# Eight-core LayerNorm, gated scan and routed FFN: three weight sets cast by GpSimd, the scaled U product transposed by DMA

**Trace summary.** One profiled execution on the slowest core, in us unless ns is written; L12 is line 12 of the kernel. 1 busy time (PEld: TensorE's weight loads), 2 busy tenths in 40 slices (PEclk: granted clock), 3 DMA queues, 4 the chain that ended last, 5 costly groups with the idle time before them and its releaser, 6 DMA issues.

```text
span 1408.8 us, 19507 instructions; the slowest of 8 cores (1404.0 to 1408.8 us)
## 1 busy us (share of the span) xinstructions
PE 1350.3 (96%) x6666; PEld 624.6 (44%) x6666; DVE 802.9 (57%) x1387; ACT 344.5 (24%) x712; POOL 60.9 (4%) x73
## 2 busy tenths in 40 slices
PE   2799999999999999999999999999997999999997
PEld 1354444444444444444444444444443444444443
DVE  4656675475547546555754654665464555555555
ACT  4583221212112121211202222121122222222221
POOL 3331000000000000000000000000000000000000
PEclk9899999999999999999999999999999999999999
DMA  9943666319264282551841331143189254454432
GB/s 236 301 93 61 109 105 90 60 26 140 45 91 84 38 118 46 90 75 31 120 86 35 60 61 34 27 90 60 57 280 280 76 176 142 136 150 135 143 106 90
DMA packets 61088, 147.21 MB, mean 104 GB/s; under 512 B 31776, under 2 KB 46272, under 8 KB 48064
## 3 DMA queue, kind: packets, MB, share of 16 engines
q0 software_dynamic: 7248, 59.94, 28.1%
q1 hardware_dynamic: 53120, 79.70, 18.7%
q10 hardware_dynamic: 624, 6.33, 1.4%
HBM read 174.43 MB, written 36.70 MB: 150 GB/s over the span
## 4 chain that ended last, share of the span: by engine, by line
PE 90%; DMA 5%; ACT 3%; DVE 1%; issue 1%; POOL 0%; DVEq 0%; ACTq 0%; SPq 0%; POOLq 0%
PE ps L423 64%; PE ps L594 14%; PE ps L512 4%; PE ps L543 4%; DMA aop<-x 3%; PE ps L413 3%; ACT aop L617 2%; DMA aop<-sg 1%; DMA aop<-wob 1%; PE ps L539 0%; PE ps L400 0%; ACT L605 0%; ACT L643 0%; PE ps L499 0%; ACT sg L643 0%
## 5 line engine op out<-in xcount | busy, mean ns | idle before, releaser
L423 PE MATMUL ps<-aop,wset 128*128 128x512 bf16 x4200 | 906.7, 379 | 0.0
L423 PEld LDWEIGHTS ps<-aop,wset 128*128 128x128 bf16 x4200 | 410.9, 98 | 495.6
L594 PE MATMUL ps<-aop,wset 128*128 128x512 bf16 x896 | 203.8, 379 | 1.2 <-DMA aop<-wob 1.2
L594 PEld LDWEIGHTS ps<-aop,wset 128*128 128x128 bf16 x896 | 87.1, 98 | 103.5 <-issue 1.7
L681 ACT ACTIVATE cu<-ps 128x512 f32<-128x512 f32 x75 | 44.7, 596 | 354.8 <-PE ps L423 343.2
L643 ACT ACTIVATE sg<-ps 128x512 bf16<-128x512 f32 x128 | 74.3, 596 | 162.6 <-DVE ps L895 67.1
L889 DVE TENSOR_TENSOR cu<-ps,cu 128x512 f32<-128x512 f32 x75 | 51.8, 690 | 95.8 <-PE ps L423 89.9
L904 DVE TENSOR_TENSOR ps<-ps,cu 128x512 f32<-128x512 f32 x75 | 52.1, 695 | 77.5 <-PE ps L423 77.5
L895 DVE TENSOR_TENSOR ps<-ps,cu 128x512 f32<-128x512 f32 x75 | 52.4, 699 | 72.6 <-PE ps L423 72.0
L892 DVE TENSOR_TENSOR cu<-ps,cu 128x512 f32<-128x512 f32 x75 | 51.8, 691 | 69.3 <-PE ps L423 68.5
L413 PE MATMUL ps<-aop,wset 128*128 128x512 bf16 x320 | 79.1, 408 | 10.0 <-ACT aop L617 10.0
(11 more groups left out here) (107 smaller groups left out, 766.8 us busy)
## 6 DMA issues: line engine op xcount, KB each, us to landing
wset<-wp POOLq DMA_DIRECT2D x45, 1024.0 KB, 10.1
aop<-x SPq DMA_DIRECT2D x16, 1024.0 KB, 17.5
wob<-wo POOLq DMA_DIRECT2D x4, 2048.0 KB, 29.1
wset<-x SPq DMA_DIRECT2D x8, 1024.0 KB, 6.2
fh<-x SPq DMA_DIRECT2D x8, 1024.0 KB, 6.3
gs<-og SPq DMA_DIRECT2D x28, 256.0 KB, 7.4
wset<-gs SPq DMA_DIRECT2D x8, 896.0 KB, 7.2
aop<-wob ACTq DMA_DIRECT2D x3, 2048.0 KB, 17.2
```

The lines of the kernel that those rows point to most:

```text
L423: ins = e.matmul(out, w_op(m, wop)[:, kk * 128:(kk + 1) * 128], a_op(i, op)[:, kk * H:(kk + 1) * H], start=(kk == 0 and name in ("P1", "P6 ...
L594: ins = e.matmul(ps[n][:], tokens, wo_sb[n][:, k * 512:(k + 1) * 512], start=False, stop=(k == KD - 1), skip_group_check=True)
```

**Old kernel.**

| what | before |
|---|---|
| time, median of 3 runs | 1409.35 us (1409.1 to 1409.57) |
| the profiled execution's own time | 1410.31 us |
| its span on the slowest core | 1408.8 us (cores 1404.0 to 1408.8) |
| TensorE matmuls busy | 1350.3 us, 96% of the span |
| VectorE busy | 802.9 us, 57% |
| ScalarE busy | 344.5 us, 24% |
| GpSimd busy | 60.9 us, 4% |
| TensorE's share of the chain that ended last | 90% |
| DMA's, ScalarE's and VectorE's share of that chain | 5%, 3%, 1% |

**Computes.**

```python
# x: [8, 2048, 2048]; one batch element per core; T = D = S = 2048
xn  = rmsnorm(layernorm(x)) * rms_w
ga, gb, zg, z, f = (xn @ W.T for W in (Wga, Wgb, Wzg, Wz, Wf))
og  = silu(ga) * gb
h   = scan(h = sigmoid(f + bf) * h + z * sigmoid(zg))      # over the tokens
x   = x + (og * h) @ Wout.T + bout + layernorm(x)
h2  = layernorm(x)
sc  = h2 @ Wr.T                                            # 32 experts
g   = softmax(sc) * top2_mask;  g = g / (g.sum() + 1e-8)
hU  = h2 @ U                                               # 32 experts x rank 16 = 512
out = x + ((g * hU) @ V) * (0.9 + 0.2 * (g @ sigmoid(attr @ Wa)))
```

**Modification.** It does several things in two stages.

First stage: weight sets 0, 1 and 2 are loaded as two float32 halves each on SyncE's queue, behind the loads of chunks 3, 4 and 7, into space that is free then; GpSimd casts them in four quarters each. VectorE now writes blocks 0 to 7 of every chunk, ScalarE blocks 8 to 15. Both engines write out chunk 3 ahead of the statistics and the scale of chunk 4, and chunk 7 ahead of those of chunk 8.

Last stage: `gu` of chunks 0 to 12 is transposed by DMA on SyncE's queue, with no TensorE transpose and no ScalarE copy. V of a chunk runs behind all four blocks of the output projection instead of between the third and the fourth. U's wait for its PSUM bank stands behind the scores. The load of V stands behind the first DMA transpose of h2. The TensorE transpose of `gu` of chunk 13 stands behind the second block of the last chunk instead of the first.

```diff
+QUARTERS = (B11, B21, T4, B22)
+WEIGHTS_BEHIND = (3, 4, 7)
...
+    wstage = [a_op(1, op).bitcast(F32) for op in (A11, A12, S3, A22)] + [cu[:, 0:2048], fh[:].bitcast(F32)]
...
+        def cast_w(m, q):
+            half = QUARTERS[q] // 2
+            e.wait_ge(st_ld[2 * m + half].sem, st_ld[2 * m + half].at(m, half))
+            e.tensor_copy(w_op(m, QUARTERS[q]), wstage[2 * m + half][:, (QUARTERS[q] % 2) * 1024:(QUARTERS[q] % 2 + 1) * 1024]
+                          ).then_inc(pool_w.sem, pool_w.mark(m, q))
...
-        e.wait_ge(x_ld[1].sem, x_ld[1].at(1))
-        load_w(0)
         for c in range(NC):
             xn_of(c)
-            if c in (1, 3):
-                load_w(c // 2 + 1)
+            if c in WEIGHTS_BEHIND:
+                for q in range(4):
+                    cast_w(WEIGHTS_BEHIND.index(c), q)
...
         for c in range(NC):
             load_x(c)
+            if c in WEIGHTS_BEHIND:
+                m = WEIGHTS_BEHIND.index(c)
+                for half in range(2):
+                    e.dma_start(out=wstage[2 * m + half], in_=wp_h[m * 128:(m + 1) * 128, half * 2048:(half + 1) * 2048]
+                                ).then_inc(st_ld[2 * m + half].sem, st_ld[2 * m + half].mark(m, half))
...
-        e.dma_start(out=v_sb, in_=vb_h[:, :]).then_inc(uv_ld[1].sem, uv_ld[1].mark("all"))
...
+        def gut_dma(c):
+            e.wait_ge(dve_route.sem, dve_route.at(c, "gu"))
+            if c >= 2:
+                e.wait_ge(pe_v.sem, pe_v.at(c - 2, 3))
+            e.dma_start_transpose(out=gut[c % 2].rearrange("p (k t) -> p k t", k=4), in_=gu[c % 2]
+                                  ).then_inc(gut_ld[c % 2].sem, gut_ld[c % 2].mark(c))
...
             if c < NC - 2:
                 h2t_dma(c)
+            if c == 0:
+                e.dma_start(out=v_sb, in_=vb_h[:, :]).then_inc(uv_ld[1].sem, uv_ld[1].mark("all"))
+            if 1 <= c < NC - 2:
+                gut_dma(c - 1)
...
         def step(h):
-            if b == 0 and sc == 0:
+            if b == 0 and p < 3:
+                e.wait_ge(pool_w.sem, pool_w.at(p, 2 * sc + 1))
+            elif b == 0 and sc == 0:
                 e.wait_ge(w_ld[p % 3].sem, w_ld[p % 3].at(p))
...
         for c in range(NC - 1):
             wout(e, c, 0)
             wout(e, c, 1)
-            if c >= 2:
-                transpose_gu(c - 2)
             wout(e, c, 2)
+            wout(e, c, 3)
             if c == 2:
                 e.wait_ge(uv_ld[1].sem, uv_ld[1].at("all"))
             if c >= 2:
                 v_of(c - 2, range(4))
-            wout(e, c, 3)
             if c == 1:
                 e.wait_ge(uv_ld[0].sem, uv_ld[0].at("all"))
             if c >= 1:
                 scores_and_u(c - 1)
 
         wout(e, NC - 1, 0)
-        transpose_gu(NC - 3)
         wout(e, NC - 1, 1)
         transpose_h2(NC - 2)
+        transpose_gu(NC - 3)
         wout(e, NC - 1, 2)
```

More of the change, by code:

```diff
@@ L80, in tr_bank @@
     return 4 + 2 * (c % 2)
-def dve_blocks(c):
-    return 8 * (c % 2)
+QUARTERS = (B11, B21, T4, B22)
+WEIGHTS_BEHIND = (3, 4, 7)
 class Signal:
@@ L219, in emit_program @@
     x_ld = [signal(f"x_ld{b}", 16) for b in range(6)]
+    st_ld = [signal(f"st_ld{b}", 16) for b in range(6)]
     w_ld = [signal(f"w_ld{s}", 16) for s in range(3)]
@@ L228, in emit_program @@
     h2t_ld = [signal(f"h2t_ld{b}", 16) for b in range(2)]
+    gut_ld = [signal(f"gut_ld{b}", 16) for b in range(2)]
     out_st = [signal(f"out_st{b}", 16) for b in range(4)]
@@ L239, in emit_program @@
     pool_xn = signal("pool_xn")
+    pool_w = signal("pool_w")
     act_aw = signal("act_aw")
@@ L387, in wait_evac @@
     def wait_evac(e, c):
-        if dve_blocks(c):
-            e.wait_ge(dve_ev.sem, dve_ev.at(c))
+        e.wait_ge(dve_ev.sem, dve_ev.at(c))
         e.wait_ge(act_ev.sem, act_ev.at(c, KD - 1))
@@ L502, in v_of @@
         def v_of(c, ns):
-            e.wait_ge(act_route.sem, act_route.at(c, "gut"))
+            if c < NC - 3:
+                e.wait_ge(gut_ld[c % 2].sem, gut_ld[c % 2].at(c))
+            else:
+                e.wait_ge(act_route.sem, act_route.at(c, "gut"))
             for n in ns:
@@ L528, in scores_and_u @@
                 e.wait_ge(h2t_ld[c % 2].sem, h2t_ld[c % 2].at(c))
-                if c >= 1:
-                    e.wait_ge(dve_out.sem, dve_out.at(c - 1, 2))
-            else:
+            else:
+                if c == NC - 2:
+                    e.wait_ge(act_route.sem, act_route.at(NC - 3, "gut"))
                 e.wait_ge(dve_ln2.sem, dve_ln2.at("h2t", c))
@@ L541, in scores_and_u @@
             ins.then_inc(pe_route.sem, pe_route.mark(c, "sc"))
+            if 1 <= c < NC - 2:
+                e.wait_ge(dve_out.sem, dve_out.at(c - 1, 2))
             for k in range(KD):
@@ L614, in evac_of @@
             e.wait_ge(pe_tr.sem, pe_tr.at(c))
-            for k in range(dve_blocks(c), KD):
+            for k in range(8, KD):
                 dst = a_op(i, (A11, A12, S3, A22)[2 * half + k // 8])
@@ L657, in scalar_program @@
         e.activation(junk[:, 1:2], junk[:, 0:1], AF.Exp)
[L658 to L663, removed]
+        scale_of(0)
+        scale_of(1)
+        e.wait_ge(rms_ld.sem, rms_ld.at("all"))
+        evac_of(0)
+        scale_of(2)
+        evac_of(1)
+        scale_of(3)
+        evac_of(2)
+        evac_of(3)
+        scale_of(4)
         for h in range(NS):
-            if 5 + h < NC:
+            if 5 + h < NC and h != 3:
                 scale_of(5 + h)
@@ L668, in scalar_program @@
                 evac_of(4 + h)
+            if h == 3:
+                scale_of(8)
             p, b, sc = STEPS[h]
@@ L742, in scalar_program @@
             bias_of(c + 1, 1)
-            if c >= 2:
-                gut_of(c - 2)
             bias_of(c + 1, 2)
@@ L749, in scalar_program @@
         bias_of(NC - 1, 3)
+        h2t_of(NC - 2)
         gut_of(NC - 3)
-        h2t_of(NC - 2)
         h2_of(NC - 1)
@@ L779, in evac_of @@
             i, half, t0 = c // 8, (c // 4) % 2, (c % 4) * 128
-            if not dve_blocks(c):
-                return
             dst = a_op(i, S3 if half else A11).rearrange("p (k t) -> p k t", k=8)[:, :, t0:t0 + 128]
@@ L857, in vector_program @@
         e.memset(junk[:], 0.0).then_inc(dve_init.sem, dve_init.mark("junk"))
[L858 to L863, removed]
+        stats_of(0)
+        stats_of(1)
+        stats_of(2)
+        e.wait_ge(rms_ld.sem, rms_ld.at("all"))
+        evac_of(0)
+        stats_of(3)
+        evac_of(1)
+        evac_of(2)
+        evac_of(3)
+        stats_of(4)
         for h in range(NS):
+            if h == 3:
+                evac_of(7)
             if 5 + h < NC:
@@ L870, in vector_program @@
                 gate_of(0, p, 0, quarter(STEPS[h]), ps[step_bank(h)])
-            if 4 + h < NC:
+            if 4 + h < NC and h != 3:
                 evac_of(4 + h)
@@ L945, in vector_program @@
             x1_of(c, 2)
+            x1_of(c, 3)
             if c >= 2:
                 add_v(e, c - 2)
-            x1_of(c, 3)
             norm2(e, c)
@@ L1030, in route_tail @@
         e.wait_ge(pe_route.sem, pe_route.at(c, "hu"))
-        if c >= 2:
+        if 2 <= c < NC - 1:
+            e.wait_ge(gut_ld[c % 2].sem, gut_ld[c % 2].at(c - 2))
+        elif c == NC - 1:
             e.wait_ge(pe_route.sem, pe_route.at(c - 2, "gut"))
```

**Predicted.** TensorE was taken to set the end nearly everywhere, so only its waits and own work count. Terms 7 + 6.5 + 2.9 + 1.8 - 0.7 = 17.5 us saved gave 1392 us, range 1383 to 1401.

**After the run.** Faster: a run takes 1.3% less time than it did.

The changed kernel takes 1391.45 us (median of 5 executions) against 1409.43 us before. The ratio is 0.9868 with a 95% interval of 0.9853 to 0.9884. In some executions, here and in the experiments, one die ran at a lower granted clock; the ratios and the ranges of times leave these out, the medians count them.

A forecast was written before the change was run, and what follows sets the result against it.

The forecast's parts named there:

- Start of the last stage: Scores wait 6.24 us for the first DMA transpose behind V's load; most goes, with part of U's slow clock: 6.5 us.
- Head: First stage: first step near 31 instead of 36.66, chunks 4 to 7 some 5 us earlier; 7 us expected to remain.
- an earlier first step: Head: chunk 3 written as soon as transposed, by two engines; first step about 31 instead of 36.66, if set 0 is cast.
- the reason given for the earlier chunks: Head: with set 2 behind chunk 7, chunks 4 to 7 should come some 5 us earlier; chunks 8 to 15 gain nothing.
- Loop: Last stage's chunks: thirteen TensorE transposes of 0.22 us leave, 2.9 us; no wait expected for a gu transpose by DMA.
- the 0.7: Last stage's loop: V right behind the fourth block leaves VectorE little room to free its banks; 0.7 us taken off.
- Tail: End of the last stage: 1.8 us of waiting for the last loop's gu should be covered by the second block.
- The way to the other side: Last stage: gu transposes queue on SyncE, some 3 us late in 12 chunks, 36 us, making 1428 us; slower given 0.05.

**Why the prediction was right in its sum, and where its terms were not.**

The forecast was 1392 us, and the kernel takes 1391.45 (1409.43 before). The main cause of the gain is waits of TensorE that were taken away, and some work with them, in three places that were measured one by one: the load of V out of the way of the first DMA transpose (6.9 us when done alone), the head (5.8 us alone), and the transposes of the scaled U product `gu` off TensorE with the order that goes with them (4.2 us alone).

- **Start of the last stage, forecast 6.5 us: right, and a little small.** With V's load alone moved behind the first transpose of h2 the kernel took 0.9951 of its time before. The scores' wait, 6.24 us on the slowest core, is gone there and on five others (0.67 and 1.24 us are left on two), and the U product behind it takes 3.61 instead of 5.19 us. The traces of the slowest core before and after the whole change give 7.98 us here, 5.95 of it the wait and 1.58 the product, which together are 1.0 above the forecast. The profile shows the cause of the wait as a queue: the transpose sat on SyncE's queue for 11.44 us with V's 2 MB ahead of it, and for 5.29 us with V's load alone moved. The Trainium skill's page "DMA: Bandwidth & Descriptors", in its section on queues, rings and completion order, says that "on each SDMA engine descriptors are consumed in ring order"; this trace agrees, as the transpose's data came sooner by moving nothing but what stood ahead of it in the same queue. It does not tell that order from V's share of the DMA engines, which the move put off as well.
- **Head, forecast 7 us: near in size (5.8 us alone, 6.4 in the traces), with a wrong step inside.** The forecast put the first step at 31 and chunks 4 to 7 some 5 us earlier; the first step started at 32.17 instead of 36.66, and step 4, the first that needs chunks 4 to 7, 5.3 us earlier. Behind step 4 nothing more is gained: by the medians of the eight cores it comes 6.3 us earlier (66.4 to 60.1), and so does the first of the 75 groups (137.7 to 131.3). But for an earlier first step by itself no gain was measured. With the new writing of the chunks alone, the first step started at 32.19 and step 4 at 65.33, as before (65.45), because TensorE then waited 3.81, 1.76 and 2.11 us for chunks 5 to 7; the times were 1407.0 and 1409.0 us, beside 1406.63 to 1409.53 for the kernel before on the same chip. What sets the pace there is the arrival of x: VectorE waited 5.39 and 3.56 us for the loads of chunks 5 and 6. And the reason given for the earlier chunks, set 2 behind chunk 7, is only a part of it: with set 2 moved there on the old casting queue and nothing else, chunk 7 started being normalized at 55.7 us instead of 59.2 and the gain was 2.4 us, where the whole change of the weights gave 53.6 and 4 us (the intervals of the two gains overlap). Whether the rest comes from the place of sets 0 and 1 in the order or from the float32 loads is open.
- **Loop, forecast 2.9 us less 0.7: the 2.9 is there and the 0.7 is not.** A chunk takes 21.12 instead of 21.34 us, 0.22 each, 2.9 us in 13 chunks. VectorE frees the banks in time though V stands right behind the fourth block: TensorE shows no wait for it inside the loop, on any of the eight cores. The forecast gave no row for this 0.7.
- **Tail, forecast 1.8 us: right.** The transposes of `gu` in the last chunks wait 0.4 us instead of 2.3; with the transposes and the order changed alone they wait 0.4 as well.
- **The way to the other side** (the transposes of `gu` by DMA landing 3 us late in each of 12 chunks, 1428 us) did not happen. The timeline has one issued at 1096.96, the DMA view a median of 2.5 us to landing, and V of that chunk starts at 1107.24: some 7.8 us to spare. The first one did queue as feared, behind a transpose of h2 that held SyncE's queue for 6.61 us: issued at 1079.49, it landed 4.1 us later, and its V starts at 1085.96, with some 2.4 us to spare.

That the sum comes within 0.6 us of the median is in part luck. With the parts changed one at a time the gains are 5.8 (head, forecast 7), 6.9 (start, 6.5) and 4.2 us (loop and tail, 4.0), 16.9 in all against 17.5 forecast, so the errors nearly cancel. In the traces of the slowest core they do not: head 6.4, start 8.0, loop 2.9, tail 1.8 and 1.2 behind the last V product make 20.3 us, the difference of the two spans and 2.8 more than forecast. The medians differ by 18.0 us; the profiled execution of before took 1410.31 us, above its median, and that of after 1390.51, below its own.

**What to carry to other kernels.**

Put what is needed first at the front of a DMA queue: 2 MB of V, first used 16 us behind the scores (1097.28 against 1081.07), held up the transpose that the scores waited for, and moving one line gave 6.9 us, the largest of the three parts as measured, though its interval (4.5 to 9.3) overlaps that of the head (3.2 to 8.5). Where a stage waits for a stream of loads, make the stream's order right before the engines behind it faster: with the stream left as it was, the faster writing of the chunks only moved the wait from one chunk to the next. A TensorE transpose in a loop that TensorE bounds can go to the DMA, if the loop has slack between the operand being made and being used; measure that slack first (here some 10 us against 2.5, and for the first chunk 6.5 against 4.1).

**What the runs showed of the hardware that was not expected.**

- Two rows of the windows view of before and after, each with its stretch, length, TensorE busy, granted clock, DMA share and GB/s, show the DMA engines full in both and the bytes different:

```profile
32.00:40.00 8.00, 3.34 (x8) 1.00 1.00 222
```

```profile
32.00:40.00 8.00, 7.83 (x35) 1.00 1.00 340
```

  The casting queue's bytes are counted as bf16 (1024 KB for a set of 2 MB of float32), so the lower rate is not by itself a slower load. In the first 75 us the three sets took 25.8% of the 16 engines' time by the casting queue, 19.4 us; in the kernel with only the weights changed, the same core's SyncE queue took 92.3% with the sets in it and 69.6% before, 17.0 us more. So the float32 loads cost the DMA engines little less than the casting ones; these 2.4 us are a candidate for the open part of the head's gain, which no run shows to be the cause.
- TensorE's clock at the start of the last stage, around the U product, before and then after, in the same view:

```profile
1075.00:1090.00 15.00, 8.93 (x49) 0.77 0.95 225
```

```profile
1066.00:1075.00 9.00, 8.71 (x56) 1.00 0.94 257
```

  In the trace of before, behind 6.24 us without a matmul, the granted clock is 0.77 of full speed in the 15 us from 1075, a mixture of its two levels, 1.2 and 2.4 GHz, and the U product takes 5.19 us; after, behind 0.29 us of pause, it is 1.00 in the 9 us from 1066 and the product takes 3.61. The Trainium skill's page "TensorE: Matmul & The Clock Gate", in Part 1, says that "the default state is throttled, and activity releases the throttle"; the trace agrees here.
- The first step of the head takes 6.53 us after and 5.37 before on the slowest core, against 3.62 for most steps behind it, while the windows view shows a clock of 1.00 for 32 to 40 in both. Over the eight cores it takes 5.5 to 6.5 us after and 5.2 to 6.2 before, so the slow first step is there in both, and the 1.16 us between the two slowest cores are not shown to be an effect of the change. Step 4, which takes 6.32 us before and 6.19 after, has a clock of 0.71 and 0.73 in the 10 us from 60; why the clock records show nothing at the first step is open.
